# Diagonal-block mask multiplies of a causal attention moved from VectorE to GpSimd

### What is the reference?

```python
def polymax(x):                       # in place of softmax
    x_lin = where((x >= -100) & (x <= 0), x, 0);  lin = where(same, -0.01 * x_lin + 1, 0)
    x_pos = where(x > 0, x, 0);                   poly = where(x > 0, x_pos ** 2 + 1, 0)
    return (poly + lin) / 1000
# x: (4, 4096, 1024) fp32, 16 heads of 64
h = layernorm(x)
q, k, v = split(h @ W_attn)
att = where(causal, q @ k.T / 8, -inf)
x = x + (polymax(att) @ v) @ W_proj
x = x + (gelu(layernorm(x) @ U1 @ V1 + b1) @ U2 @ V2 + b2)
```

### Which lines change?

GpSimd gets an instruction stream and a semaphore ("P") of its own. The two mask multiplies of a masked pass are issued to it. It waits for ScalarE's z and for TensorE's last reader of the buffer, and ahead of the second multiply for VectorE's g. TensorE's V product waits for both VectorE and, in a masked pass, GpSimd; ScalarE waits for GpSimd before it writes z again. No operand, shape or type differs.

```diff
+        wait_misc("gpsimd")
...
                         if masked:
+                            b.wait("scalar", "P", zw_rel[sb])
                             b.op("scalar", lambda e, o=zb[:, sb, :, :],
...
                         if masked:
                             midx = ktg % 2
-                            b.op("vector", lambda e, o=zmb[:, sb, :, :],
-                                 z=zb[:, sb, :, :], m=masksb[:, midx, :, :]:
-                                 e.tensor_mul(o, z, m), inc="V")
-                            b.wait("vector", "V", gcnt[idx])
-                            mcnt[idx] = b.op("vector",
+                            b.wait("gpsimd", "S", s_rel[sb])
+                            b.wait("gpsimd", "T", g_rel[sb])
+                            zw_rel[sb] = b.op("gpsimd", lambda e, o=zmb[:, sb, :, :],
+                                              z=zb[:, sb, :, :], m=masksb[:, midx, :, :]:
+                                              e.tensor_mul(o, z, m), inc="P")
+                            b.wait("gpsimd", "V", gcnt[idx])
+                            mcnt[idx] = b.op("gpsimd",
                                              lambda e, o=gb[:, 2 * sb:2 * sb + 2, 0:128],
                                              m=masksb[:, midx, :, :]:
-                                             e.tensor_mul(o, o, m), inc="V")
+                                             e.tensor_mul(o, o, m), inc="P")
                         e_rel[sb] = b.cnt["V"]
...
-                        b.wait("tensor", "V", mcnt[idx] if is_m(idx) else gcnt[idx])
+                        b.wait("tensor", "V", gcnt[idx])
+                        if is_m(idx):
+                            b.wait("tensor", "P", mcnt[idx])
```

More of the change, by code:

```diff
@@ L28 @@
 class Build:
-    ENGINES = ("sync", "tensor", "scalar", "vector")
+    ENGINES = ("sync", "tensor", "scalar", "vector", "gpsimd")
     def __init__(self, nc):
@@ L34, in __init__ @@
         self.sem_handles = {}
-        self.cnt = {"T": 0, "S": 0, "V": 0}
+        self.cnt = {"T": 0, "S": 0, "V": 0, "P": 0}
         self.last_wait = {e: {s: 0 for s in self.cnt} for e in self.ENGINES}
@@ L45, in init_sems @@
         self.dma_n = 0
-    ENG_SEM = {"tensor": "T", "scalar": "S", "vector": "V"}
+    ENG_SEM = {"tensor": "T", "scalar": "S", "vector": "V", "gpsimd": "P"}
     def op(self, eng, fn, inc=None, ss=False):
@@ L1090, in finish @@
 def finish(nc, b, stack, dump_t, dump_src, counts):
-    b.wait_all("sync", counts, sems=("T", "S", "V"))
+    b.wait_all("sync", counts, sems=("T", "S", "V", "P"))
     for name, ap in dump_t.items():
```

### Where does the old version spend its time?

How to read it: one execution, slowest core, us unless ns; L and a number is a source line. 1 busy time by engine, 2 the same in 40 slices (tenths; PEclk the granted TensorE clock), 3 DMA queues, 4 the chain that set the end, 5 groups by cost and what they waited for, 6 DMA issues and landing times.

```text
span 2147.6 us, 22480 instructions; the slowest of 8 cores (2131.1 to 2147.6 us)
## 1 busy us (share of the span) xinstructions
PE 1309.1 (61%) x6880; PEld 473.9 (22%) x6880; DVE 1257.2 (59%) x2171; ACT 760.4 (35%) x1074; POOL 0.2 (0%) x4
## 2 busy tenths in 40 slices
PE   3423286478666777677655557667771741478776
PEld 0001133243222221111112223222220310023332
DVE  3558433245889999999972223689993223334422
ACT  1100000002677777777750000467771000143233
POOL 0000000000000000000000000000000000000000
PEclk8755597798556667777877889656665875578898
DMA  5445201200000000000002100000003333001011
GB/s 161 157 125 188 78 26 53 78 1 1 1 1 1 1 1 1 1 1 1 1 20 59 50 29 1 1 1 1 1 1 100 115 117 99 0 0 40 40 40 40
DMA packets 37333, 87.67 MB, mean 41 GB/s; under 512 B 1889, under 2 KB 7266, under 8 KB 37218
## 3 DMA queue, kind: packets, MB, share of 16 engines
q1 hardware_dynamic: 30498, 75.75, 10.8%
q10 hardware_dynamic: 6720, 10.49, 1.6%
HBM read 77.85 MB, written 8.39 MB: 40 GB/s over the span
## 4 chain that ended last, share of the span: by engine, by line
PE 40%; DVE 27%; issue 16%; DMA 11%; ACT 4%; DVEq 1%; SPq 0%; ACTq 0%
DVE poolD L719 14%; DMA poolD<-W_attn 5%; PE ps L751 5%; PE ps L687 3%; PE ps L1049 3%; PE ps L862 3%; PE ps L611 3%; PE ps L1030 3%; PE ps L591 3%; PE ps L633 3%; PE ps L847 3%; PE ps L946 3%; ACT poolD L707 2%; DVE poolD L731 1%; DMA poolD<-W_proj 1%
## 5 line engine op out<-in xcount | busy, mean ns | idle before, releaser
L707 ACT ACTIVATE poolD<-ps 128x1024 bf16<-128x1024 f32 (+3 forms) x640 | 560.8, 901 | 856.1 <-PE ps L687 680.9
L719 DVE SCALAR_TENSOR_TENSOR poolD<-poolD 128x1024 bf16<-128x1024 bf16 (+3 forms) x640 | 646.8, 1056 | 44.9 <-ACT poolD L707 23.2
L751 PE MATMUL ps<-poolD,poolA 128*64 128x512 bf16 (+3 forms) x1280 | 311.0, 471 | 228.4 <-DVE poolD L719 118.4
L687 PE MATMUL ps<-poolB,poolA 64*128 64x512 bf16 (+3 forms) x1280 | 286.0, 473 | 33.8 <-ACT poolD L711 16.4
L751 PEld LDWEIGHTS ps<-poolD,poolA 128*64 128x64 bf16 x1280 | 94.2, 119 | 420.5 <-issue 420.5
L1041 ACT ACTIVATE poolC<-ps,sb_b1s 128x512 bf16<-128x512 f32 x128 | 87.8, 688 | 126.7 <-PE ps L1030 125.9
L711 ACT ACTIVATE poolD<-ps,consts 128x256 bf16<-128x256 f32 x256 | 124.2, 485 | 0.0
L687 PEld LDWEIGHTS ps<-poolB,poolA 64*128 64x128 bf16 x1280 | 65.1, 102 | 238.3 <-issue 237.2
L946 PE MATMUL ps<-poolC,poolD 128*128 128x512 bf16 x256 | 65.3, 423 | 59.0 <-DVE poolD L896 39.4
L364 ACT ACTIVATE poolD<-ps 1x512 f32<-1x512 f32 x4 | 2.3, 587 | 243.2 <-PE ps L360 243.2
L759 PE MATMUL ps<-poolD,poolA 128*64 128x128 bf16 x512 | 86.8, 306 | 0.0
(11 more groups left out here) (100 smaller groups left out, 1157.6 us busy)
## 6 DMA issues: line engine op xcount, KB each, us to landing
poolD<-x_t SPq DMA_DIRECT2D x8, 2048.0 KB, 9.8
poolA<-x_t SPq DMA_DIRECT2D x8, 2048.0 KB, 10.1
poolD<-W_attn SPq DMA_DIRECT2D x12, 1024.0 KB, 5.0
poolD<-W_attn SPq DMA_DIRECT2D x16, 512.0 KB, 3.6
poolC<-x_own_t SPq DMA_DIRECT2D x4, 2048.0 KB, 8.3
y<-poolC SPq DMA_DIRECT2D x4, 2048.0 KB, 6.6
poolD<-W_proj SPq DMA_DIRECT2D x8, 512.0 KB, 3.8
poolD<-U ACTq DMA_DIRECT2D x5, 512.0 KB, 4.7
```

The source lines that it names most:

```text
L687: e.matmul(o, l, r, skip_group_check=True, start=True, stop=True, tile_position=tp),
L707: e.activation(o, i, AF.Relu), inc="S")
L719: e.scalar_tensor_tensor(o, i, 0.01, i, ALU.add, ALU.mult),
L751: e.matmul(o, l, r, skip_group_check=True, start=st, stop=True, tile_position=tp),
```

### How fast was the old version?

| | |
|---|---|
| time, median of 3 runs | 2151.22 us (2148.88 to 2152.82) |
| profiled execution: its time, and the span of its slowest core | 2149.17 us, 2147.6 us |
| busy over the span | PE 1309.1, VectorE 1257.2, ScalarE 760.4, GpSimd 0.2 us |
| chain that ended last, by engine | PE 40%, DVE 27%, issue 16%, DMA 11%, ACT 4% |
| masked passes | 256, with two mask multiplies each: L726 72.0 us, L731 72.0 us |
| waiting for L731 | PE L751 104.5 us in 210 waits, ACT L707 18.4 us in 59 |
| VectorE and ScalarE busy from 900 to 1000 us | 91.25 and 75.51 us |

### Did it help?

Slower: a run takes 8.3% more time than it did.

The changed kernel takes 2324.89 us (median of 10 runs, 2321.93 us the lowest) against 2148.35 us for the kernel before on the same chips: ratio 1.0835, 95% interval 1.0799 to 1.0872, or 176.5 us slower. Medians are over all runs; ratios and intervals leave out runs in the slower state, in which one die ran at a lower clock (here one run, 2392.80 us).

A forecast was written before the change was run, and what follows sets the result against it. VectorE was taken to bound the masked passes. Without overlap, GpSimd's 1.12 us for VectorE's 0.56 us a pass adds 144 us over 256 passes, less a few us of VectorE idle time: 2285 us, range 2145 to 2370 us.

The forecast's parts named there:

- VectorE bounds the masked passes: Masked attention passes: VectorE needs 1.38 us a pass against ScalarE's 1.19 us, 11.0 of a head pair's 12.0 us.
- A GpSimd multiply costs twice VectorE's 281 ns: Mask multiplies on GpSimd: assumed twice VectorE's 281 ns, 1.12 us a pass, bounded by one and three times.
- The two engines don't run side by side: Masked passes: squares and multiplies both read SBUF, so VectorE or GpSimd waits while the other's instruction runs.
- A pass therefore costs the sum of both: Masked pass: 0.815 us of squares plus 1.12 us of GpSimd, 1.94 for 1.38 us; 256 passes add 144 us.
- The strongest way to the other side: Masked passes: engines overlap fully, 48 us saved less about 8 us, 2110 us; faster by over 0.2% had chance 0.13.

### Why was the prediction right?

The change takes the two 128 x 256 mask multiplies of each of 256 masked attention passes from VectorE to GpSimd. The kernel got 8.4% slower, 2324.89 us against 2148.35 us. The main cause is that two instructions which both read from SBUF hold each other up: VectorE's squares, (e + 0.01) e, which take e from SBUF as both inputs, and GpSimd's multiplies. It accounts for about 134 of the 176.5 us. With GpSimd's two instructions kept at the same length (667 ns) but only writing, the kernel was 42 us slower than before; the other 134 us went with the reads. The 42 us, with an interval of 26 to 57 us, are GpSimd's length. That run also dropped the mask and let TensorE read z directly, with one wait of ScalarE more, so the split is good to a few tens of microseconds. It took away both of GpSimd's reads; whether a multiply with one input from SBUF would be held up too was not tried.

- **VectorE bounds the masked passes: right, its load mis-sized.** The prediction added durations, 0.815 us of squares and 0.56 us of multiplies, to 1.38 us, and so had VectorE nearly full: 11.0 us of the 12.0 us of a head pair (two heads, eight masked passes). But records of successive VectorE instructions overlap. In the timeline of before, VectorE alone, with the last multiply of the head pair:

```profile
563.23 0.28 DVE L726 TENSOR_TENSOR poolD<-poolD,sb_masksb 128x256 bf16<-128x256 bf16 x1
563.43 0.28 DVE L731 TENSOR_TENSOR poolD<-poolD,sb_masksb 128x256 bf16<-128x256 bf16 x1
563.64 0.68 DVE L719 SCALAR_TENSOR_TENSOR poolD<-poolD 128x512 bf16<-128x512 bf16 x1
564.24 0.28 DVE L726 TENSOR_TENSOR poolD<-poolD,sb_masksb 128x256 bf16<-128x256 bf16 x1
...
566.93 0.28 DVE L731 TENSOR_TENSOR poolD<-poolD,sb_masksb 128x256 bf16<-128x256 bf16 x1
```

  The multiplies start 0.20 us apart though each lasts 0.28 us. The two held VectorE for 0.41 us a pass, and the pass from 563.23 us on took 1.01 us where the sum says 1.24 us. The first square of this head pair starts at 557.67 us and its last multiply ends at 567.21 us, so the eight passes took 9.5 us, not 11.0 us. With only writes on GpSimd (667 ns each) VectorE's busy time fell by 88 us (1257.2 to 1169.5 us), not 144 us. That VectorE did bound is shown by the run with 311 ns memsets on GpSimd: 2097.71 us, 52 us faster than before.

- **A GpSimd multiply costs twice VectorE's 281 ns: too low.** Undisturbed it took 657 to 662 ns, 2.35 times; a pass 1.32 us and not 1.12 us. From start to start it is 0.62 us against 0.20 us. The Trainium skill's "GPSIMD Engine Reference", section 3.1, has 1.96 times for a 2048-element fp32 add; this trace has more for 256 bf16 columns.

- **The two engines don't run side by side: right.** The kernel before with two more multiplies of the mask on GpSimd, into a buffer that nobody reads or waits for, took 2346.34 us against 2146.35 us. When GpSimd only wrote, the 256-column square took 426 ns against 415 ns before. The Trainium skill's "SBUF — State Buffer", section "Who interferes with whom", says both: a VectorE instruction with two SBUF inputs contends with a GpSimd instruction that reads SBUF and not with one that only writes. The trace agrees.

- **A pass therefore costs the sum of both, 1.94 us against 1.38 us, 144 us in all: right in kind and near in size, the size by two errors that partly cancel.** GpSimd sets the pace in the changed kernel, but it waits out a square in each pass, so the square stands in the sum as forecast: two multiplies of 1.25 us from start to start and 0.59 us of waiting make the 1.84 us a pass. The first error is the price of the multiplies: the exchange cost 1.25 less 0.41 us, 0.84 us a pass, and not 0.56 us. The second is that the squares count whole: of 0.74 us from start to start (0.815 us less the 0.08 us by which records overlap) only 0.59 us stayed in the pass. Together 0.69 us, and the head pair grew from 12.0 to 17.6 us, 0.70 us a pass, against the forecast 0.56 us. The waiting goes both ways: VectorE's squares grew by 0.22 us a pass (702.3 less 646.8 us, over 256), GpSimd's two multiplies from 1.32 to 1.92 us (1050 and 866 ns). The Trainium skill's "SBUF — State Buffer", section "SBUF: two separate sides", has whichever of the two starts first keep the shared ports for the whole instruction while the other fully blocks. GpSimd's side agrees but for 0.23 us. VectorE's does not quite: beside multiplies of 0.66 us in a row its instructions lost 0.41 us each.

- **The strongest way to the other side, full overlap and 2110 us: its time was wrong.** Without any contention the kernel took 2192.49 us, still slower. The prediction compared 1.12 us of GpSimd with ScalarE's 1.19 us as if only the throughput counted and allowed 0.25 us for the ends of a head pair. With a step of 667 ns the pair took 13.6 us, 1.6 us more than before. The side that wins needs GpSimd at about VectorE's price: at 311 ns it took 2097.71 us.

The predicted 2285 us fell 40 us short, nearly all of it those 0.14 us a pass (0.70 less 0.56 us), 36 us over 256 passes. With the multiplies priced at their 0.84 us a pass and the squares still counted whole, the same sum gives about 2366 us, 41 us too much, so that it came this near is in part luck.

### What carries over to other kernels?

- Before moving work from a full VectorE to an idle GpSimd, look at what both read: if the VectorE instructions left have two SBUF inputs and the moved one reads SBUF, count on both being held up. Here moving either one of the two multiplies alone lost 74 or 94 us, so a smaller share was no way out.
- Price GpSimd's instruction by the start-to-start time where nothing holds it, not by its mean, and compare it with the start-to-start time of the one that it replaces (0.62 against 0.20 us here), not with durations.
- An added engine that nobody waits for, and the same step with its reads taken away, separate contention from length.

### What did the runs show of the hardware?

- GpSimd's 128 x 256 bf16 multiply of two SBUF tensors took 657 to 662 ns undisturbed; its memset 311 ns at 256 bf16 columns and 667 ns at 684. A memset that waits for the one in front starts 0.43 us after it.
- Beside GpSimd's multiplies in a row, VectorE's held instructions lost the same 0.41 us, at 256 columns (0.70 for 0.28 us) as at 1024 (1.63 for 1.22 us). The second of two successive VectorE multiplies was not held up at all (0.28 us). With only the g multiply on GpSimd, held instructions lost 0.47 us (0.75 for 0.28 us, 1.42 for 0.95 us). So VectorE waits for less than a whole GpSimd multiply of 0.66 us.
- A GpSimd multiply that was held by a square took the square's own time and 0.43 us: 0.84, 1.11, 1.38 and 1.65 us beside 256, 512, 768 and 1024 elements. So GpSimd waits for nearly a whole VectorE instruction, and the longer that is, the more it loses.
- GpSimd's memsets left VectorE's squares alone: 1220 ns at 1024 columns against 1217 ns.
